# Moving a value tile and the next batch's x tiles by one iteration in a fused cross-attention kernel

## The diff under test

Value tile 5 leaves the place before the loop and goes into iteration 0, tile 6 into iteration 1, tiles 7 and 8 into iteration 2. The x tiles 0 to 4, three in iteration 0 and two in iteration 1 before, are all split in iteration 1, and spread over ScalarE's and GpSimd's other work there. SyncE issues the loads of x tiles 2 to 4 in iteration 1.

```diff
--- before.py
+++ after.py
@@ -168,13 +168,13 @@
         X_TILES = (B - 1) * G
 
         def x_iteration(n):
-            return (0, 0, 0, 1, 1)[n] if n < G else n - 3
+            return 1 if n < G else n - 3
 
         def x_tiles(u):
             return [n for n in range(X_TILES) if x_iteration(n) == u]
 
 
-        V_IN = {0: (6,), 1: (7,), 2: (8,), 3: (9,)}
+        V_IN = {0: (5,), 1: (6,), 2: (7, 8), 3: (9,)}
         WO_IN = {4: (0, 1, 2), 5: (3, 4)}
         WO_DVE = (2, 4)
 
@@ -284,12 +284,11 @@
             store_v(4)
             sp.wait_ge(s_ready, 4)
             load_keys(G + 1)
-            store_v(5)
             for u in range(UNITS - 1):
                 b, g = u // G, u % G
                 if u - 6 >= 0:
                     store_tile(u - 6)
-                for n in (x_tiles(0)[2:] if u == 0 else []) + x_tiles(u + 1):
+                for n in (x_tiles(1)[2:] if u == 1 else []) + (x_tiles(u + 1) if u >= 1 else []):
                     load_x(n)
 
                 if b == 0 and g >= 2:
@@ -387,10 +386,12 @@
             for u in range(-2, UNITS):
                 if unit(u + 1):
                     normalise(u + 1, 1)
-                for n in x_tiles(u):
+                for n in x_tiles(u)[:2]:
                     x_lo(n)
                 if unit(u + 2):
                     normalise(u + 2, 0)
+                for n in x_tiles(u)[2:]:
+                    x_lo(n)
                 for k in WO_IN.get(u, ()):
                     if k not in WO_DVE:
                         wo_lo(k)
@@ -467,18 +468,21 @@
             queries_hi(2)
             move_v(4)
             exponentials(1, 1)
-            move_v(5)
             act.wait_ge(k_stored[1], 32)
             for u in range(UNITS):
                 attention_hi(u)
-                for n in x_tiles(u):
+                for n in x_tiles(u)[:2]:
                     x_hi(n)
                 if unit(u + 2):
                     exponentials(u + 2, 0)
                 if unit(u + 3):
                     queries_hi(u + 3)
+                for n in x_tiles(u)[2:4]:
+                    x_hi(n)
                 if unit(u + 2):
                     exponentials(u + 2, 1)
+                for n in x_tiles(u)[4:]:
+                    x_hi(n)
                 for n in V_IN.get(u, ()):
                     move_v(n)
                 for k in WO_IN.get(u, ()):
@@ -729,7 +733,6 @@
             queries(2)
             values(4)
             scores(1, 1)
-            values(5)
             for u in range(UNITS - 1):
                 attend(u)
                 if unit(u + 2):
```

## The program it belongs to

```python
# x: (8, 512, 640), ctx: (8, 77, 1024), float32; 20 heads of 32
q = heads(x @ wq)
k = heads(ctx @ wk)
v = heads(ctx @ wv)
p = softmax(q @ k.T / sqrt(32))         # over the 77 keys
out = merge(p @ v) @ wo + bias + x      # (8, 512, 640)
```

## The kernel as it stood

| | us |
|---|---|
| median of 3 runs | 507.75 (507.36 to 508.38) |
| the profiled execution: time / span | 509.14 / 507.3 |
| PE busy | 486.5 (96%) |
| DVE busy | 374.3 (74%) |
| ACT / POOL busy | 159.3 / 163.0 |
| one maximum L514 / subtraction L516 / sum L522 (DVE) | 0.79 / 0.80 / 0.80 |
| one transpose L533 / low half L491 of 512 columns (DVE) | 0.84 / 0.65 |
| one normalise L373 / low half of x L379 (POOL) | 1.23 / 1.29 |
| one exponential L428 (ACT) | 0.72 |

### Profiler output for the unedited kernel

The page is one execution under the profiler, slowest core; times in us unless marked ns, Lnnn a source line. Parts: engine busy times, 40 slices in busy tenths (PEclk is TensorE's granted clock), DMA queues, the critical chain, the costliest instruction groups (busy, mean ns, idle before and its releaser), DMA issues.

```text
span 507.3 us, 13787 instructions
## 1 busy us (share of the span) xinstructions
PE 486.5 (96%) x6033; PEld 412.7 (81%) x6033; DVE 374.3 (74%) x575; ACT 159.3 (31%) x263; POOL 163.0 (32%) x147
## 2 busy tenths in 40 slices
PE   7999999999559999999999999999999999999797
PEld 7999998888448888888888888888888888888686
DVE  5874455888538888888888888888888888888613
ACT  6844123433313323332333233323332322222100
POOL 2081014543433333433343334333433331212100
PEclk9999999999759999999999999999999999999899
DMA  8995212233313423442334233423342333112322
GB/s 300 338 318 208 66 46 69 76 101 112 121 47 110 135 76 90 119 122 79 90 110 132 80 92 116 125 80 91 106 124 89 92 96 91 44 43 72 103 100 103
DMA packets 46293, 57.20 MB, mean 113 GB/s; under 512 B 16442, under 2 KB 26650, under 8 KB 46234
## 3 DMA queue, kind: packets, MB, share of 16 engines
q1 hardware_dynamic: 46234, 56.33, 36.0%
HBM read 41.08 MB, written 15.22 MB: 111 GB/s over the span
## 4 chain that ended last, share of the span: by engine, by line
PE 91%; DVE 3%; DMA 2%; ACT 2%; POOL 1%; issue 1%; SPq 0%; DVEq 0%; ACTq 0%
PE psum L631 54%; PE psum L661 14%; PE psum L680 10%; PE psum L623 6%; PE psum L605 6%; DMA work<-wk 1%; DVE work L516 1%; DVE smax L514 1%; ACT work L428 1%; DVE arena L491 1%; POOL arena L384 1%; DMA work<-wo 1%; DMA xstage<-xT 1%; DVE ssum L522 0%; ACT arena L448 0%
## 5 line engine op out<-in xcount | busy, mean ns | idle before, releaser
L631 PE MATMUL psum<-arena 128*128 128x512 f32 (+1 forms) x1215 | 291.1, 392 | 8.5 <-POOL arena L384 5.7
L631 PEld LDWEIGHTS psum<-arena 128*128 128x128 f32 x1215 | 225.8, 191 | 52.9 <-POOL arena L384 6.1
L373 POOL TENSOR_TENSOR work<-work,ssum 128x616 f32<-128x616 f32 x80 | 98.1, 1226 | 241.5 <-DVE ssum L524 241.5
L428 ACT ACTIVATE work<-work 128x616 f32<-128x616 f32 x80 | 57.6, 721 | 174.1 <-DVE work L516 174.1
L661 PE MATMUL psum<-arena 128*128 128x308 f32 x480 | 85.9, 314 | 6.8 <-DVE work L516 6.7
L522 DVE TENSOR_REDUCE ssum<-work 128x8 f32<-128x616 f32 x80 | 63.6, 795 | 36.4 <-ACT work L428 35.0
L661 PEld LDWEIGHTS psum<-arena 128*128 128x128 f32 x480 | 72.9, 190 | 18.1 <-issue 8.7
L533 DVE STREAM_TRANSPOSE work<-work 128x640 f32<-128x640 f32 x80 | 67.0, 838 | 18.2 <-PE psum L680 18.2
L491 DVE TENSOR_TENSOR arena<-psum,arena 128x512 fp32r<-128x512 f32 (+1 forms) x90 | 57.8, 648 | 25.5 <-ACT arena L432 16.5
L514 DVE TENSOR_REDUCE smax<-psum 128x8 f32<-128x616 f32 x80 | 62.9, 786 | 8.4 <-PE psum L661 8.4
L516 DVE TENSOR_TENSOR work<-psum,smax 128x616 f32<-128x616 f32 x80 | 64.0, 800 | 2.8
(11 more groups left out here) (23 smaller groups left out, 106.5 us busy)
## 6 DMA issues: line engine op xcount, KB each, us to landing
xstage<-xT SPq DMA_DIRECT2D x37, 256.0 KB, 3.9
io<-xT SPq DMA_DIRECT2D x35, 256.0 KB, 3.9
outT<-io SPq DMA_DIRECT2D x35, 256.0 KB, 2.8
arena<-v_scratch SPq DMA_DIRECT2D x96, 40.0 KB
k_scratch<-arena SPq DMA_DIRECT2D x4, 770.0 KB, 5.5
arena<-k_scratch SPq DMA_DIRECT2D x140, 19.2 KB, 2.1
work<-wk SPq DMA_DIRECT2D x8, 320.0 KB, 4.6
work<-wv SPq DMA_DIRECT2D x8, 320.0 KB, 5.5
```

Of the source, the lines that this page charges most:

```text
L373: nc.gpsimd.tensor_tensor(p, p, rows8(ssum, i).unsqueeze(3).broadcast_to([P, TT, 2, KEYS]), ALU.mult).then_inc(norm_done, 1)
L428: nc.scalar.activation(p, p, ACT.Exp, scale=SCALE).then_inc(exp_done, 1)
L631: last = nc.tensor.matmul(psum[:, bank, cols], w[:, a, k, m * P:(m + 1) * P], moving[:, c, k, cols], start=(k == 0 and i == 0), stop=(k == ...
```

## Forecast, written ahead of the run

TensorE was taken to bound this stretch, its arithmetic unchanged, so only waits count: +1.0 - 0.65 + 1.75 + 0.5 = +2.6 us, with the output-weight stall only shifting. Forecast 510.3 us, range 508.2 to 512.2.

## Measured

New time over old: 1.005, so close to no change.

The changed kernel took 511.09 us (median of 6 runs, 509.74 to 511.45) against 508.06 us for the kernel before in the same 6 rounds (507.21 to 508.71). The ratio of the runs is estimated at 1.005, with a 95% interval from 1.0034 to 1.0066 (the two medians divided give 1.006). It is slower by about half a per cent.

The account below looks back on a forecast made before the run.

Parts of the forecast that it names:

- Without value tile 5 ahead of the loop TensorE waits for VectorE: From attention 0 to queries 3: scores (2,0) wait 0.4 us for a subtraction, then 0.55 us more for VectorE; +1.0 us.
- Iteration 1 loses the wait that late x tiles had caused: Iteration 1, 10.24 us against 9.58 for iteration 0: a calmer iteration 0 should remove its scores' wait for DVE; -0.65 us.
- Queries 5 wait for the fifth x tile: Iteration 2: five x tiles pass two staging buffers, tile 4's low half ends at T+13.75 instead of T+12.0; +1.75 us.
- Two value tiles in one bank: Iteration 2: value tile 8 waits for ScalarE to empty tile 7's PSUM bank, 0.37 us and two handovers; +0.5 us.
- The stall at the output weights only shifts: At the output weights, behind the lengthened stretch: the stall should only shift, adding no term to the +2.6 us.
- the rival, a clock that returns sooner: Output-weight stall: an earlier clock return gives back most of 2.9 us, ending at 507.5 us; no chance of its own.
- the first term: Front, value tile 5 gone between scores of unit 1 and attention 0: TensorE waits for VectorE, +1.0 us.

## Looking back

### Why the kernel became slower, and the prediction held

**The main cause** is the chain of the five x tiles through two staging buffers in one iteration. The queries of unit 5, in iteration 2, need all five. With all of them in iteration 1, those queries started 4.13 us into iteration 2 instead of 2.38. That is +1.75 us of the 2.64 us by which the stretch grew from the scores (1,1), the second half of the scores of unit 1, to the attention of unit 3. The load of tile 4, the fifth, could be issued only when tile 2's low half had freed its buffer (94.59 us), ScalarE had the tile 2.66 us later, and its low half on GpSimd ended at 99.23. With tile 4 in a buffer of its own, and all else as changed, iteration 2 was 1.66 us shorter and the kernel took 509.55 us (ratio to the kernel before 1.0022, against 1.005 for the change). With the x part of the change alone it took 509.88 us (ratio 1.0029), and the wait was there with 1.66 us.

The chain is the largest term, but not most of the net loss. The x part alone lengthened the stretch by 1.17 us, since it also took 0.67 us out of iteration 1. The other 1.47 us, by subtraction, go with the places of the value tiles: value tile 5 no longer covers VectorE's work ahead of the loop, and tiles 7 and 8 stand in one PSUM bank.

A load of 256 KB took 2.64 and 2.74 us from its issue to ScalarE's start here, tiles 4 (94.61 to 97.25) and 2 (89.70 to 92.44). The Trainium skill's page "SBUF — State Buffer", section "The DMA setup-cost knee", gives each transfer about 2 us that do not depend on its size, and a fit that makes 2.6 us of 256 KB, as an estimate; the trace agrees for these two. Tile 3, issued between them at 90.95, took 3.49 us. A tile that stands behind a buffer pays this on the path; a tile loaded ahead did not.

Point by point, from the forecast of 510.3 us (508.2 to 512.2, slower with 0.78):

- *Without value tile 5 ahead of the loop TensorE waits for VectorE, +1.0 us.* Measured +0.85. The wait before the first half of the scores of unit 2 was 0.40 us, as forecast. At the second half the weight load was idle for 0.45 us where 0.55 was forecast, and only 0.30 us of it were lost in time (4.59 us from the queries to the value tile, against 4.29 before); VectorE got from one subtraction to the next in 4.66 us instead of 4.9. The rest, some 0.15 us, is spread over the other rows. Value tile 5 had been the work under which VectorE finished the subtraction for which TensorE now waits.
- *Iteration 1 loses the wait that late x tiles had caused, -0.65 us.* Measured 10.24 to 9.59. The x part alone gave 9.57, so the gain belongs to the x tiles.
- *Queries 5 wait for the fifth x tile, +1.75 us.* Measured +1.75. The path was the forecast one, but that the figure is met to the hundredth is luck: tile 4 was at ScalarE 11.59 us after the start of iteration 1 where 11.8 was forecast, and its low half was done at 13.57 where 13.75 was, 0.18 us early; the queries then started 0.15 us behind it, which the sum did not have. One part was too short: tile 3 reached ScalarE at 94.44, 3.5 us after tile 1's low half had freed its buffer (90.92), while the 2.7 us of another load stood for all of them. It cost nothing, because tile 4 hangs on tile 2.
- *Two value tiles in one bank, +0.5 us.* The wait was 0.47 us, and tile 7 to tile 8 took 3.47 us where a tile takes 2.93, so 0.54. With tile 8 in another bank iteration 2 was shorter by 0.61 us. The small rest of iteration 2, 0.15 us, was not in the sum.
- *The stall at the output weights only shifts.* Nearly: it came back at the same place with the same waits (5.65 and 5.72 us), but gave back 0.38 us, since the projection behind it took 6.16 instead of 6.52 us. So the rival, a clock that returns sooner, gave at most 0.4 us in this pair of profiles, and not most of the 2.9 us, as it would have had to; whether the 0.4 comes from the change or from the single execution is open.

Sum of the stretch: forecast +2.6, measured +2.64 in the trace, and +0.5% (1.7 to 3.4 us) in the times. That the sum is met so closely is partly luck: the first term was 0.15 us too large, and 0.15 us of iteration 2 had no term. In the trace of the whole kernel the difference is only 1.7 us (509.0 - 507.3), because the profiled execution after had been 0.71 us ahead when the scores (1,1) began, and by the 0.38 us above.

The terms also hold when they are taken apart: with the x part alone the stretch grew by 1.17 us, which is -0.67 in iteration 1, +1.86 in iteration 2 and -0.02 ahead of them; without the wait for tile 4 it grew by 0.98, which is +0.85, -0.65, +0.54 and a rest of 0.24.

### What to carry to other kernels

When a row of tiles goes through N staging buffers, tile k can be loaded only when tile k - N is used up, so each step of that chain costs a whole load latency (2.7 us here) and the work of two engines; count the chain up to the deadline of its last tile before squeezing the tiles into one iteration, or give the last tile any free piece of memory. Filler work on the bottleneck engine is worth most where another engine would otherwise be waited for: one value tile per iteration hides the softmax chain, two in one iteration hide nothing more (VectorE stood idle for 4.1 us there, ahead of 111.86) and wait for one another in a shared bank. What memory a tile overwrites ties moves together: the x of batch 1 is written over the part of wv that value tile 5 reads, so with that tile in iteration 0 the x tiles could not be split there. This is read from the program; x tiles in iteration 0 beside value tile 5 were not run.

### What was not expected of the hardware

The stall at the output weights has the same waits, within about 0.2 us, in all five kernels, but its clock came back at different times. TensorE waited 5.7 us twice there, and the granted clock fell to 0.50, the lower of its two levels (1.2 GHz). In the kernel after it was 1.00 from 130 to 135 us, 0.83 from 135 to 140 (the first wait ended at 138.96) and 0.50 from 140 to 150; then 0.81 from 150 to 155 and 1.00 behind. Windows of the kernels before, after and of the one with tile 8 in another bank, from 145 to 150 us (us, busy time of PE, PEld, DVE, ACT, POOL, granted clock, DMA share, GB/s), in this order:

```profile
145.00:150.00 5.00, 5.00 (x13) 3.84 (x13) 0.00 (x0) 0.00 (x0) 0.66 (x1) 0.50 0.22 65
```

```profile
145.00:150.00 5.00, 3.42 (x8) 2.77 (x9) 1.48 (x1) 0.00 (x0) 2.56 (x2) 0.50 0.25 68
```

```profile
145.00:150.00 5.00, 3.77 (x10) 3.03 (x11) 1.13 (x1) 0.00 (x0) 2.21 (x2) 0.56 0.26 68
```

The first projection behind the stall started at 144.69, 146.59 and 146.23 us in these, and took 6.52, 6.16 and 5.15 us, where 3.6 is the time at full clock. In the third the clock rose within this window already. In the kernel with the x part alone it started at 146.03 and took 6.21 us, in the one with tile 4 in its own buffer 145.51 and 6.12. So the later starts all go with a shorter projection, by 0.3 to 1.4 us in single profiles, but how much shorter does not follow from how much later. By this the profiled execution of the kernel with tile 8 in another bank (509.28 us) looks better than its median (510.49). The Trainium skill's page "TensorE: Matmul & The Clock Gate", section "What's actually happening", says that a gate ahead of the array is set by how busy the array has been; the trace agrees as far as the clock fell around the first idle time and rose during the projection (0.81 from 150 to 155 us, over which its last 2.75 us ran). Whether these differences belong to the kernels or to the single executions was not told apart.
